# Later units for the root, norm, logits, choice and gates of the last two batches, with the last gates transposed in an added turn 12

## The diff under test

The steps of batch 7 from the root on are placed one unit later (`exp` and `is_top` end up in the unit of `top`), its transposed gates in unit 0 of a new turn 12, and the transposed gates of batch 6 two units later. Chunk (1, 8), which followed the turns, is put in the same unit 0 of turn 12. No step is added or left out; what changes is the order in which the engines meet the steps between the chunks. On TensorE the transposed norm and the logits of batch 7 now each stand behind one more chunk, the transposed gates of batch 6 behind two more, and those of batch 7 stand where they stood, between chunks (1, 7) and (1, 8).

```diff
-    LAST_LAG = 4
+    LAST_LAG = 5
...
-        early_units = ((8, 10), (1, 2, 4, 6, 8, 10), (0, 1, 2, 4, 6, 7, 8, 9, 10))
+        early_units = ((8, 10), (1, 2, 4, 6, 8, 10), (0, 1, 2, 4, 6, 7, 8, 9, 10), (0,))
...
-            ("chosen", 6): (11, 2), ("gate", 6): (11, 2), ("g_parts", 6): (11, 3), ("gates", 6): (11, 6),
-            ("recip", 7): (10, 1), ("rden", 7): (10, 5), ("o", 7): (10, 7), ("rstd2", 7): (11, 0), ("norm2", 7): (11, 0),
-            ("xn2", 7): (11, 2), ("router", 7): (11, 4), ("top", 7): (11, 5), ("xl", 7): (11, 3), ("exp", 7): (11, 6),
-            ("is_top", 7): (11, 5), ("chosen", 7): (11, 9), ("gate", 7): (11, 9), ("g_parts", 7): (11, 9),
+            ("chosen", 6): (11, 2), ("gate", 6): (11, 2), ("g_parts", 6): (11, 3), ("gates", 6): (11, 8),
+            ("recip", 7): (10, 1), ("rden", 7): (10, 5), ("o", 7): (10, 7), ("rstd2", 7): (11, 1), ("norm2", 7): (11, 1),
+            ("xn2", 7): (11, 3), ("xl", 7): (11, 4), ("router", 7): (11, 5), ("top", 7): (11, 6), ("is_top", 7): (11, 6),
+            ("exp", 7): (11, 6), ("chosen", 7): (11, 10), ("gate", 7): (11, 10), ("g_parts", 7): (11, 10), ("gates", 7): (12, 0),
```

## What the kernel has to compute

```python
x = x + attention(layernorm(x), ctx, ctx, Wq, Wk, Wv, Wo, bq, bk, bv, bo)   # 16 heads of 8, causal softmax
xt = layernorm(x)                                                          # over 128 features
shared = einsum('tse,she->th', gelu(einsum('th,seh->tse', xt, shared_up)), shared_down)      # 2 experts of 64
probs = softmax(xt @ router_w.T)                                           # 16 routed experts
topk_p, topk_i = top_k(probs, 4)
gate = zeros_like(probs).at[rows, topk_i].add(topk_p)
act = gelu(einsum('th,reh->tre', xt, routed_up)) * gate[:, :, None]        # 16 experts of 64
routed = einsum('tre,rhe->th', act, routed_down)
x = x + shared + routed
```

## Baseline

| | before |
|---|---|
| median of 3 runs | 217.01 us (214.48 to 219.2) |
| the profiled execution | 218.47 us |
| its span in the profile | 216.7 us |
| TensorE (PE) busy | 185.3 us, 86% of the span |
| VectorE (DVE) busy | 167.2 us, 77% |
| ScalarE (ACT) busy | 144.2 us, 67% |
| GpSimd (POOL) busy | 111.2 us, 51% |
| shares of the chain that ended last | PE 51%, DVE 15%, POOL 9%, issue 9%, SP's queue 8% |

### Its profile

How to read it: one execution, slowest core, us unless ns; L and a number is a source line. 1 busy time by engine, 2 the same in 40 slices (tenths; PEclk the granted TensorE clock), 3 DMA queues, 4 the chain that set the end, 5 groups by cost and what they waited for, 6 DMA issues and landing times.

```text
span 216.7 us, 5060 instructions
## 1 busy us (share of the span) xinstructions
PE 185.3 (86%) x1546; PEld 135.4 (62%) x1546; DVE 167.2 (77%) x610; ACT 144.2 (67%) x277; POOL 111.2 (51%) x213
## 2 busy tenths in 40 slices
PE   0650878966999999999999998899986999999992
PEld 0330556654667777777777674477864888787870
DVE  5559798852688999999999896159967497787781
ACT  8373423854776878778787868877655477668551
POOL 8529652695465866858668667623645700000000
PEclk9999997997899999999999999999999699999999
DMA  3487413023133232232322300100000010010011
GB/s 77 98 233 252 107 28 100 2 80 84 43 80 99 63 103 73 77 101 67 105 67 78 82 29 3 33 27 5 3 0 0 2 50 0 3 48 0 13 36 48
DMA packets 23737, 12.99 MB, mean 60 GB/s; under 512 B 4696, under 2 KB 23400, under 8 KB 23712
## 3 DMA queue, kind: packets, MB, share of 16 engines
q1 hardware_dynamic: 23616, 12.65, 21.3%
q0 software_dynamic: 96, 0.03, 0.1%
HBM read 3.86 MB, written 1.05 MB: 23 GB/s over the span
## 4 chain that ended last, share of the span: by engine, by line
PE 51%; DVE 15%; POOL 9%; issue 9%; SPq 8%; DMA 3%; ACT 3%; DVEq 0%; POOLq 0%; ACTq 0%
PE psum L1006 5%; PE psum L988 4%; PE psum L968 4%; SPq L372 4%; DVE sb_masked L815 3%; PE psum L930 3%; PE psum L927 3%; PE psum L928 3%; PE psum L911 3%; PE psum L912 3%; PE psum L910 3%; POOL sb_probs L462 3%; PE psum L919 3%; POOL sb_ex L529 3%; DMA sb_x<-in_x 2%
## 5 line engine op out<-in xcount | busy, mean ns | idle before, releaser
L626 ACT ACTIVATE sb_probs<-psum 128x512 f32<-128x512 f32 x96 | 54.3, 603 | 7.9 <-PE psum L988 6.6
L462 POOL TENSOR_SCALAR_AFFINE_SELECT sb_probs<-sb_probs 128x256 f32<-128x256 f32 (+1 forms) x96 | 45.2, 488 | 18.7 <-ACT sb_probs L626 17.8
L815 DVE CUSTOM_DVE_ANT_0 sb_masked<-psum,sb_fut_w 128x256 bf16<-128x256 f32 x128 | 47.4, 418 | 4.7 <-PE psum L968 4.6
L570 ACT ACTIVATE sb_probs<-psum 128x512 f32<-128x512 f32 x36 | 21.6, 600 | 18.1 <-PE psum L912 18.0
L968 PE MATMUL psum<-sb_qk_op 96*128 96x256 bf16 x128 | 26.1, 290 | 8.4 <-issue 6.4
L712 DVE TENSOR_TENSOR sb_probs<-sb_probs,psum 128x512 f32<-128x512 f32 x32 | 21.9, 683 | 9.8 <-ACT sb_probs L570 9.8
L821 DVE TENSOR_REDUCE sb_mx<-psum 128x4 f32<-128x512 f32 x32 | 21.6, 675 | 7.8 <-PE psum L974 7.6
L988 PE MATMUL psum<-sb_qk_op 128*128 128x256 bf16 x128 | 24.9, 277 | 1.0 <-ACT sb_probs L626 0.7
L719 DVE TENSOR_TENSOR sb_hid_l<-sb_probs,sb_hid_h 128x512 fp32r<-128x512 f32 x36 | 24.7, 685 | 0.2
L576 ACT CAST sb_hid_h<-sb_probs 128x512 fp32r<-128x512 f32 x36 | 22.1, 614 | 2.7 <-DVE sb_probs L712 2.7
L1006 PE MATMUL psum<-sb_probs,sb_v_op 128*32 128x256 f32 x256 | 20.9, 398 | 1.9 <-POOL sb_probs L462 1.0
(11 more groups left out here) (116 smaller groups left out, 415.1 us busy)
## 6 DMA issues: line engine op xcount, KB each, us to landing
sb_qk_op<-sb_qk SPq DMA_DIRECT2D x96, 64.0 KB
sb_ctx<-in_ctx_t SPq DMA_DIRECT2D x8, 128.0 KB, 2.3
sb_num<-sb_o_raw SPq DMA_DIRECT2D x8, 128.0 KB, 2.1
out<-sb_o_raw SPq DMA_DIRECT2D x4, 256.0 KB, 2.3
sb_x<-in_x SPq DMA_DIRECT2D x3, 256.0 KB, 5.7
sb_probs<-in_rup_t SPq DMA_DIRECT2D x1, 512.0 KB, 5.8
sb_probs<-in_rdown SPq DMA_DIRECT2D x1, 512.0 KB, 6.2
sb_x<-in_x SPq DMA_DIRECT2D x2, 128.0 KB, 2.4
```

What stands on the lines that cost most here:

```text
L462: nc.gpsimd.affine_select(out=v, in_=v, compare_op=ALU.is_ge, fill=0.0, base=0, pattern=[[0, v.shape[1]], [1, P]], channel_multiplier=-1). ...
L570: nc.scalar.activation(gel[buf[k]], psum[:, k % UP_BANKS, :], ACT.Gelu).then_inc(u_gelu, 1)
L626: nc.scalar.activation(probs[g][:, u * BANK:(u + 1) * BANK], psum[:, BANK_S + n % SB, :], ACT.Exp, scale=float(DH) ** -0.5).then_inc(s_exp, 1)
L815: nc.vector.tensor_tensor_reduce(masked[:, 2 * (t % 4) + n, :], psum[:, BANK_M + t % MB, S * n:S * n + S], fut_w[:, :], -1.0, 3.0e38, ALU. ...
```

## A guess before measuring

TensorE was taken to set the pace where the change acts; 0.7 + 2.0 + 1.5 = 4.2 us won, less a new wait of 1.0 us, gave 3.2 us saved, or 213.8 us, with a range of 211.0 to 216.6 us.

## On the chip

The edit saved 1.1% of the run time.

| | before | after |
|---|---|---|
| median of 19 runs | 217.78 us (214.48 to 219.5) | 213.72 us (212.61 to 217.32) |
| the profiled execution | 218.47 us | 215.27 us |
| its span, mean granted clock | 216.7 us, 0.974 | 213.4 us, 0.991 |

The ratio of the times is 0.9885, with a 95% interval of 0.9843 to 0.9927. It is formed over the executions within 1.5% of each kernel's fastest, so it leaves out those of the kernel before above 217.7 us (10 of 19) and those of the changed kernel above 215.8 us (4 of 19), and is nearer to 1 than the ratio of the medians. The kernel became faster by 1.2%, on 217.78 us some 2.5 us (1.6 to 3.4); the medians lie 4.1 us apart, the two profiled spans 3.3 us.

What follows compares the result with a forecast made beforehand.

Steps and rivals of the forecast that it cites:

- The shared bank's wait of 2.0 us: Turn 11, TensorE: batch 6's transposed gates wait for VectorE to read batch 7's logits; forecast to go, saving 2.0 us.
- The room for those gates: Batch 6's transposed gates were forecast to meet a bank read about two chunks earlier.
- The fall of the clock: Lower granted clock behind the longer wait in turn 11; forecast to go, winning back 1.5 us of lost work.
- The norm's wait of 0.7 us: Turn 11, TensorE: the wait at batch 7's transposed norm; forecast to go, saving 0.7 us.
- The new wait of about 1.0 us in front of chunk (1, 8): TensorE before chunk (1, 8): batch 7's choice, one more VectorE chunk later, forecast to cost about 1.0 us.
- The way to a slower kernel: Late logits and exponential of batch 7: TensorE waits 3 us or more at the last gates, clock falls longer; about 218.5 us.

## Review

### Why the prediction was right, and where its steps were off

The main cause of the gain is one wait: the transposed gates of batch 6 stood on TensorE in front of chunk (1, 3) and had to wait 2.0 us until VectorE had read batch 7's logits from the same bank. With those gates alone placed two units later, and nothing else changed, the stretch from batch 6's exponential to the last addition took 56.21 us, against 56.27 us with the whole change. The kernel before took 59.74 us for it in one execution, in which the granted clock fell behind the wait, and 58.16 us in another, in which it did not: 58.16 - 56.21 = 1.95 us is the wait alone. With those gates alone put back into the changed kernel, a wait of 2.4 us returned, and the time was 218.46 us, no better than the 218.12 us of the kernel before on that chip. The wait in the kernel before, behind VectorE's last read of the logits, and the product that follows:

```profile
166.39 0.17 DVE L766 TENSOR_TENSOR sb_lgm<-psum,sb_top 128x32 f32<-128x32 f32 x1
...
166.71 0.41 PE L1099 MATMUL psum<-sb_id_f,sb_g_parts 128*128 128x128 f32 x2 [1.99 <-DVE sb_lgm L766]
...
166.87 0.48 PE L910 MATMUL psum<-sb_xh,sb_up_h 128*128 128x512 f32 x1
```

The predicted time was 213.8 us and the measured median 213.72 us; the profiled span became 3.3 us shorter, where 3.2 us were forecast. That they lie so close is in part luck: the forecast started from a median of 217.01 us over three executions, which became 217.78 us over 19, and it counted a fall of the clock that the kernel before has in some executions and not in others. Step by step:

- The shared bank's wait of 2.0 us was to go, and went. It was paid in full because TensorE does nothing of what stands behind it in its program: the first product of chunk (1, 3) started at 166.87 us, 0.16 us behind the start of the transposed gates at 166.71. The Trainium skill, "PSUM — Partial Sum Buffer", section "Engine vs sequencer instructions", states that matmuls start and complete in program order; the trace agrees, by that 2.0 us of idle TensorE.
- The room for those gates was called about two chunks. It was about one: the logits were read by 166.06 us, the gates came at 167.63 us, 1.57 us later, and a chunk takes 1.63 us (from 169.48 to 171.11 us). The two chunks, 3.3 us, and the 0.35 us of block 0's transposes between them first had to fill the 2.0 us by which TensorE had come too early, and only what is left is room. The later place of the logits hardly counts: with batch 6's gates alone moved and the logits where they stood, the room was 1.78 us. The error cost nothing, since the room sufficed.
- The fall of the clock, taken as 1.5 us that the change would win back, has the right size and the wrong certainty. Setting two profiled executions of the unchanged kernel side by side, one lost 1.58 us to the lower level behind the wait (a granted clock of 0.80 and 0.86 in two windows of 5 us) and one kept 1.00 behind the same 2.0 us. Without the fall the change is worth 58.16 - 56.27 = 1.89 us, which is 2.0 + 0.7 - 0.9 = 1.8 us of waits to within 0.1 us; with it, 3.47 us. Since the fall belongs to the single execution, the term should have stood in the range, and the forecast sum is that of an execution with the fall. The measured 2.5 us (1.6 to 3.4) lies between the two.
- The norm's wait of 0.7 us was to go entirely, and went: TensorE started batch 7's transposed norm at 161.49 us, 0.24 us behind the start of the product in front of it, without a wait. What the later root, norm and logits are worth by themselves is 0.68 us: 56.21 us without them, 55.53 us with them, in two kernels that both lack the waits at the gates.
- The new wait of about 1.0 us in front of chunk (1, 8) came, as 0.91 us. With batch 7's choice alone put back by one chunk it was gone and the stretch 0.74 us shorter. So the later norm and the later choice cancel, and what is left is the move of batch 6's gates.
- The way to a slower kernel was that the logits are read later, GpSimd's exponential ends late, and TensorE waits long at the last gates. It did not come: the exponential of batch 7 began 12.59 us behind that of batch 6 (166.14 and 153.55 us), where it had begun 13.27 us behind it (166.64 and 153.37 us). But the long wait can be made in another way: with batch 7's choice one chunk later still, TensorE waited 2.54 us there, the clock fell to 0.82 and 0.84 in two windows of 5 us, and the stretch grew by 3.20 us over that of the whole change, the gain nearly undone (216.12 us, a ratio of 0.9973 to the kernel before).

### What to carry to other kernels

On an engine that sets the pace and runs in program order, a small step that waits for another engine holds up all the work behind it; look in the timeline for when its input is really there, and place it just behind that, not earlier. Place the producer and the consumer together: here three steps were moved later alike, one of them (the choice) had no room, and its 0.74 us ate the 0.68 us that another (the norm) had won. A clock that falls behind a gap is to be counted as a chance and not as a sure term, until a second execution has shown it.

### What the runs showed of the hardware

The clock of TensorE is not the same in two executions of one kernel. It has two levels, 1.2 and 2.4 GHz; the window from 50 to 55 us ran at a mean of 0.69 of the higher one in the first profiled execution of the kernel before and at 1.00 in the second, and batch 6's exponential then started at 153.37 and at 151.14 us. Over the eight profiled executions of all kernels here, it started at 153.37 to 154.53 us in the three with a low clock in that window (0.69, 0.74 and 0.76) and at 150.98 to 151.50 us in the five with 1.00. This scatter lies in front of everything that the change touches, and is about as large as its effect.

A small GpSimd instruction took three times as long when it met VectorE at work. Batch 7's variance step in the kernel before, and then in the changed kernel, in the timelines of all engines:

```profile
158.79 0.22 POOL L499 TENSOR_SCALAR sb_var<-sb_mv 128x2 f32<-128x2 f32 x1
```

```profile
158.95 0.69 DVE L719 TENSOR_TENSOR sb_hid_l<-sb_probs,sb_hid_h 128x512 fp32r<-128x512 f32 x1
158.96 0.75 POOL L499 TENSOR_SCALAR sb_var<-sb_mv 128x2 f32<-128x2 f32 x1
```

In the first, VectorE was idle; in the second its subtraction of two SBUF inputs had begun 0.01 us earlier, and the GpSimd step ended 0.07 us behind the subtraction. The same step took 0.72 to 0.76 us in the three other kernels in which the norm stands behind that chunk, and 0.22 us in the one in which only batch 6's gates were moved. The Trainium skill, "SBUF — State Buffer", section "SBUF: two separate sides", states that a VectorE instruction with two SBUF inputs and a GpSimd instruction that reads SBUF lock a shared pair of ports against each other for a whole instruction; the trace agrees, by 0.75 in place of 0.22 us. It delayed the norm by about half a microsecond, which cost TensorE nothing, as the norm still came in time.
